# Attention with a softmax over the heads: the order of context, sums and reciprocal copies

## The edit

ScalarE copies a unit's reciprocals into the bank right behind the exponential of the own banks, ahead of the copy of the sum, and waits for the earlier probabilities before that. TensorE's `z_sum` waits for this copy in place of the probabilities. VectorE's `probabilities` wait for the copy of the sum as well. The last quarter of the context moves from behind `z_sum` to the two quarters in front of it.

```diff
@@ reciprocal_to_psum (ScalarE)
             def reciprocal_to_psum(u, k, count):
+                wait(act, s_p, u)
                 act.wait_ge(s_r, count)
                 act.copy(r_of(k), in_pair(rr, k)).then_inc(s_rc, 1)
@@ step (ScalarE)
                 act.activation(e[:, 0:1024], own_heads(par), ACT.Exp, scale=SCALE).then_inc(s_e01, 1)
                 pairs = qb * (PER_BLOCK // 2) + pair * (BODY // 2)
+                if exists(u - LAG) and not (isinstance(u, int) and u - LAG >= LAST):
+                    reciprocal_to_psum(u - LAG, j - LAG, pairs + (j - LAG) // 2 + 1)
                 if j % 2 == 1 and exists(u - 3) and not exact(u - 3):
                     add_two(pairs + (j - 3) // 2 + 1)
                 if exists(u - 1):
                     z_to_sbuf(u - 1, j - 1, pairs + (j - 1) // 2 - 1)
-                if exists(u - LAG) and not (isinstance(u, int) and u - LAG >= LAST):
-                    reciprocal_to_psum(u - LAG, j - LAG, pairs + (j - LAG) // 2 + 1)
@@ probabilities (VectorE)
                 dve.wait_ge(s_rc, u + 1)
+                dve.wait_ge(s_zc, u + LAG)
@@ z_sum (TensorE)
-                wait(pe, s_p, min(u - LAG + 1, LAST) if isinstance(u, int) else u - LAG + 1)
+                wait(pe, s_rc, min(u - LAG + 2, LAST) if isinstance(u, int) else u - LAG + 2)
+                if isinstance(u, int) and u - LAG + 1 >= LAST:
+                    pe.wait_ge(s_p, LAST)
@@ step (TensorE)
                 if filling:
-                    context(past, k, False, qb, pair, (1, 2))
+                    context(past, k, False, qb, pair, (1, 2, 3))
                 mlp_rest(u, 1)
                 if later and opens:
                     project(qb - 1)
                 if exists(u - 1) and not by_vector(u - 1):
                     z_sum(u - 1, j - 1)
                 mlp_rest(u, 2)
-                if filling:
-                    context(past, k, False, qb, pair, (3,))
```

## What the kernel has to compute

```python
xn = layernorm(x)                                   # [2048, 128]
Q, K, V = projections of xn                         # 16 heads of 8
scores = einsum('bhqd,bhkd->bhqk', Q, K) * scale    # [16, 2048, 2048]
attn = softmax(scores, axis=1)                      # over the heads
context = einsum('bhqk,bhkd->bhqd', attn, V)
out = x + context @ Wo.T + bo + mixture_of_experts(xn)
```

## Baseline

| | |
|---|---|
| median of 3 runs | 1222.34 us (1222.31 to 1222.38) |
| profiled execution, its time | 1222.38 us |
| profiled execution, its span | 1220.4 us |
| granted TensorE clock | 1.0 of full speed |
| busy PE / DVE / POOL / ACT | 1207.0 / 1185.8 / 1132.2 / 865.0 us |
| of the stretch from 500 to 600 us: PE / DVE / POOL / ACT | 100.00 / 100.00 / 97.87 / 73.20 us |
| DVE's waits for the output projection (L914 <- L1207) | 3.3 us, 3 times |

### Its profile

How to read it: one execution, slowest core, us unless ns; L and a number is a source line. 1 busy time by engine, 2 the same in 40 slices (tenths; PEclk the granted TensorE clock), 3 DMA queues, 4 the chain that set the end, 5 groups by cost and what they waited for, 6 DMA issues and landing times.

```text
span 1220.4 us, 38927 instructions
## 1 busy us (share of the span) xinstructions
PE 1207.0 (99%) x15742; PEld 782.7 (64%) x15742; DVE 1185.8 (97%) x669; ACT 865.0 (71%) x1980; POOL 1132.2 (93%) x811
## 2 busy tenths in 40 slices
PE   8999999999999999999999999999999999999998
PEld 4367666666666666666666666666666666666666
DVE  8579999999999999999999999999999999999998
ACT  5456777777776777777777677777777677777774
POOL 4638999999999999999999999999999999999997
PEclk9999999999999999999999999999999999999999
DMA  2510110010011100000010110011011101000100
GB/s 81 128 62 12 38 37 29 26 37 37 27 67 39 41 24 37 37 27 28 37 70 35 39 37 28 27 37 37 27 50 54 40 27 37 37 27 28 37 28 19
DMA packets 32995, 47.73 MB, mean 39 GB/s; under 512 B 14384, under 2 KB 18608, under 8 KB 32944
## 3 DMA queue, kind: packets, MB, share of 16 engines
q1 hardware_dynamic: 32512, 46.60, 10.9%
q10 hardware_dynamic: 432, 0.40, 0.1%
HBM read 26.03 MB, written 4.19 MB: 25 GB/s over the span
## 4 chain that ended last, share of the span: by engine, by line
PE 75%; DVE 21%; issue 2%; ACT 2%; DMA 0%; POOL 0%; DVEq 0%; SPq 0%; ACTq 0%
PE context_bank L1177 20%; PE scores L1119 18%; PE normalizers L1191 17%; PE scores L1149 14%; DVE mx L891 10%; DVE ex L899 9%; PE scores L1090 2%; PE scores L1069 1%; PE context_bank L1033 1%; ACT ex L705 0%; PE scores L1074 0%; DMA x_sb<-x 0%; ACT ex L708 0%; DVE rt L942 0%; PE scores L1199 0%
## 5 line engine op out<-in xcount | busy, mean ns | idle before, releaser
L562 POOL TENSOR_TENSOR xnT<-ex 128x1024 f32<-128x1024 f32 x255 | 601.2, 2358 | 43.4 <-ACT ex L711 40.4
L891 DVE TENSOR_REDUCE mx<-scores 128x128 bf16<-128x2048 f32 x256 | 584.3, 2282 | 2.6 <-PE scores L1119 2.4
L899 DVE TENSOR_TENSOR ex<-ex,normalizers 128x2048 f32<-128x2048 f32 x250 | 568.9, 2276 | 0.0
L1177 PE MATMUL context_bank<-ex,v_st 128*32 128x128 f32 x8192 | 377.6, 281 | 0.9 <-DVE ex L907 0.9
L570 POOL TENSOR_TENSOR w_sb<-xnT 128x512 f32<-128x512 f32 x250 | 319.6, 1278 | 19.6
L1119 PE MATMUL scores<-q_st,k_st 72*128 72x128 bf16 x4096 | 326.2, 221 | 2.1 <-ACT ex L705 0.9
L1119 PEld LDWEIGHTS scores<-q_st,k_st 72*128 72x128 bf16 x4096 | 231.4, 97 | 111.3 <-issue 89.7
L1191 PE MATMUL normalizers<-w_sb,ident 128*128 128x128 f32 x2000 | 289.2, 288 | 0.5 <-DVE ex L899 0.5
L1177 PEld LDWEIGHTS context_bank<-ex,v_st 128*32 128x32 f32 x8192 | 178.8, 109 | 161.4 <-issue 105.1
L1191 PEld LDWEIGHTS normalizers<-w_sb,ident 128*128 128x128 f32 x2000 | 242.1, 191 | 49.1 <-issue 48.3
L1149 PE MATMUL scores<-mx,neg_ident 128*128 128x512 bf16 x1024 | 265.2, 382 | 1.8 <-DVE mx L891 1.6
(11 more groups left out here) (140 smaller groups left out, 317.0 us busy)
## 6 DMA issues: line engine op xcount, KB each, us to landing
k_st<-k_parts SPq DMA_DIRECT2D x64, 288.0 KB
v_st<-v_pad SPq DMA_DIRECT2D x64, 256.0 KB, 2.3
q_st<-q_parts SPq DMA_DIRECT2D x48, 96.0 KB
k_parts<-ex SPq DMA_DIRECT2D x12, 128.0 KB, 2.0
q_parts<-ex SPq DMA_DIRECT2D x12, 128.0 KB, 2.0
x_sb<-x SPq DMA_DIRECT2D x4, 256.0 KB, 5.0
out<-hid SPq DMA_DIRECT2D x3, 256.0 KB, 2.4
w_sb<-w SPq DMA_DIRECT2D x1, 640.0 KB, 3.8
```

Source lines behind the costliest of these rows:

```text
L562: pool.tensor_tensor(sum2[:, j % 2, :], e[:, 0:1024], e[:, 1024:2048], ALU.add).then_inc(s_pair, 1)
L891: dve.tensor_reduce(mx[:, par, :], all_heads(par), AX.X, ALU.max).then_inc(s_m, 1)
L899: dve.tensor_tensor(e, e, r, ALU.mult).then_inc(s_p, 1)
L1177: ins = pe.matmul(ps_c[32 * jj:32 * jj + 32, P * s:P * s + P], v_st[:, (k // QS) % 2, h, :], ex[:, k % EBUF, P * h:P * h + P], start=False ...
```

## A guess before measuring

VectorE was taken as full and setting the pace; the probabilities' release, +0.05 us per unit, was to be cancelled by TensorE's saved 0.2 us, leaving the time at about 1223 us. Range 1218 to 1236 us.

## Timing with the edit

The kernel now needs 0.66% more time.

The changed kernel takes 1229.97 us (median of 6 runs, 1229.76 to 1232.31) against 1222.34 us: a ratio of 1.0066, with a 95% interval from 1.0053 to 1.0079. It is slower by 7.6 us.

The account below looks back on a forecast made before the run.

Parts of the forecast that it names:

- the rival's 1235 us: Probabilities' release: 0.05 us uncancelled, or sums also await the early reciprocal copy; 12.5 us in 250 units; slower: 0.38.
- VectorE sets the pace: VectorE's maximum and probabilities, 2.28 us each, run back to back; nothing in the diff shortens them, so no steady gain.
- Joining the last eight context matmuls to the sixteen: TensorE's context: the last eight matmuls should cost 0.21 instead of 0.43 us, room but not time while VectorE is full.
- The sum comes about 0.21 us later: Ahead of the probabilities: sum 0.21 us later, but only its 0.28 us copy behind it, where two copies took 0.44.
- no slack in front of the probabilities: Before the change, in the unit read, ScalarE's reciprocal copy ended at 607.41, 0.04 us before VectorE started at 607.45.
- the predicted 0.05 us: Later release of the probabilities per unit: 0.21 + 0.28 - 0.44 = +0.05 us.
- the cancelling: TensorE's saved 0.2 us can start the shift and the chain slightly earlier and cancel the 0.05 us.

## Looking back

### Why the prediction was right in part and wrong in its forecast

The main cause of the 7.6 us: the sum of the heads is ready later than before, and the probabilities on VectorE, which is full, hang on it. In every second unit of the changed kernel (the even ones, in which ScalarE does not add the constant two for the reciprocal) the sum starts 0.69 us behind the maximum in place of 0.42, ScalarE's last copy ends at 2.13 us in place of 2.06, and VectorE starts the probabilities at 2.23 us in place of 2.20. With a quarter of the sum left out, so that its copy began 0.22 us earlier, the changed kernel took 1222.09 us, the time of before. Of the 7.6 us, 3.1 us come about only with the added second wait of the probabilities: without their wait for the reciprocal copy the changed kernel took 1226.84 us.

The forecast was about 1223 us. The measured 1229.97 us lies inside the stated range of 1218 to 1236 us because that range was drawn wide enough for the rival's 1235 us.

Point by point:

- VectorE sets the pace and nothing in the diff shortens it, so no gain. This held: its operations follow each other at 2.20 us before, and the kernel did not become faster.
- Joining the last eight context matmuls to the sixteen saves TensorE 0.21 us per unit, which is room and not time. This held: 24 matmuls took 0.86 us against 0.64 + 0.43 us, TensorE's busy time fell from 1207.0 to 1191.6 us, and its weight loads for the shift now wait 67.2 us for the maximum.
- The sum comes about 0.21 us later because of the context in front of it. This held, and a wait came on top. The last matmul of the context ahead of the sum starts 0.43 us behind the maximum in place of 0.21. In 108 of 243 units the sum follows it by 0.20 us, as before; in the other 135 by 0.26 us, 0.14 us behind the end of the early reciprocal copy, for which it waits there. With only two quarters in front and the reciprocal copy early, that copy alone held the sum back to 0.65 to 0.74 us. The prediction had this wait only as a part of its rival.
- There was no slack in front of the probabilities. That was read from one unit that stands just behind the loop's turn. There the copy ended 0.04 us ahead of VectorE; in most units it ended 0.15 us ahead (2.06 and 2.20 us). With that margin the predicted 0.05 us would have cost nothing in most units.
- The failed step is the cancelling: TensorE's saved time was to start the shift earlier and make up for the 0.05 us. The shift cannot start ahead of the maximum that it subtracts; its load started 2.34 us behind the maximum's start in both kernels (medians). The saved time became TensorE's wait. So "about 1223 us" was wrong; the rival, that the lateness is not cancelled, happened, at 7.6 us and not at 12.5.

Two terms were missing from the sum.

The first is where VectorE's second wait stands. In the trace each multiplication of the probabilities waits itself for one of its two signals, and an instruction in front of it for the other. Where the multiplication itself waited for the signal that came last, it started as little as 0.03 us behind that signal, with one wait and with two. Where the instruction in front waited for it, the least was 0.10 us with a semaphore instruction and 0.12 us with a register instruction. In the changed kernel the last signal is the copy of the sum, and in 203 of the 250 units a semaphore instruction in front waits for it. When the wait for the reciprocal copy was left out of the changed kernel, which the sum implies anyway, the multiplication itself waited for the copy of the sum, the time fell from 1229.97 to 1226.84 us, and the late starts of the even units disappeared with all copies at the same offsets. So 3.1 of the 7.6 us need the second wait; the late sum alone would have fitted under the margin there. Whether the two waits in the other order would have saved the same, no run shows.

The trace holds 39347 instructions after against 38927 before: VectorE has 203 semaphore instructions more and ScalarE 249, TensorE 32 fewer. The Trainium skill (Perfetto Trace Analysis, Identifying Dependency Chains) says that an instruction that waits for several engines may get separate semaphore instructions put in front of it; the trace agrees with its 203 more on VectorE, where both signals come from one engine, ScalarE.

The second is the loop's turn on ScalarE. Its later copy of the sum moves its own reciprocal steps behind it from an end at 2.62 to 2.77 us, and 0.17 to 0.20 us of ScalarE's time at the turn, which existed before, then delays the next exponential and with it the maximum (with the wait for the reciprocal copy left out, by 0.07 to 0.19 us in 23 loop bodies). That is most of what is left in that kernel: 3.8 us between the 12th maximum and the last loop bodies, of 4.3 us. It vanishes as well when a quarter of the sum is left out. The trace has two register instructions of ScalarE's in that time, of 0.05 and 0.04 us, one of them at the line that opens the loop; no run takes them away by themselves. The 0.9 us among the first units of the attention, where TensorE also works on the rest of the mixture of experts, was not taken apart either.

The order could not simply be loosened. The Trainium skill (PSUM — Partial Sum Buffer, PSUM bank collisions raise a hardware error) has it that two engines must not access the same partitions of one bank at the same time, and the sums, both copies and the probabilities share one; no run here shows that.

### What to carry to other kernels

Where an engine is full, add up the chain that releases its next instruction, from the slowest signal to its start, in several units and not in one, the units around the loop's turn apart; only what exceeds the margin there costs time. Relieving another engine gives nothing unless that engine ends the chain: here 0.21 us per unit of saved matmul time became waiting. When a new order of work makes one wait imply another, drop the implied one: here that was worth 3.1 us. Where two waits must stay, look in the trace which of them the instruction itself carries.

### What was not expected of the hardware

What a second wait costs hangs on where the last signal is waited for. With VectorE's second wait added to the kernel before, and nothing else changed, a unit whose multiplication itself waited for the last signal started 0.03 us behind it, in time; the next unit, in which a register instruction in front waited for the last signal, started 0.12 us behind it, late. In the changed kernel, with a semaphore instruction in front, it was 0.10 us. On TensorE the sum followed ScalarE's early reciprocal copy by 0.05 us where no semaphore instruction stood in front, and by 0.14 us where one did (only two quarters of the context in front). A semaphore instruction in front whose signal had come early cost nothing: in nearly all of the 203 units of that kernel that have one, VectorE starts 2.20 us behind the maximum, as before.

The context's move alone cost 21.3 us, the reciprocal copy's move with the new waits alone 46.7 us, both together 7.6 us: the wait that one of them makes is filled by the work that the other moves.
